# A second accumulator bank for the tail products, with every engine's list reordered

## Chip, cores and metric

The kernel runs on one core of a Trainium2 chip. The metric is device time in microseconds, the median of three runs. Five engines work side by side and are held together by semaphores only: TensorE (PE, matmuls and transposes), VectorE (DVE), ScalarE (ACT), GpSimd (POOL), and SyncE (SP), which only issues DMAs. Each of them takes its instructions strictly in the order of its own list.

## What is computed

A residual attention layer, then a residual feed-forward layer, on 128 sequences of 32 tokens with 256 features. Cut to what matters:

```python
a   = x @ W_base.T + lora(x, itok_B_0_3)             # one of 4 adapters per sequence
q, k, v = split(a @ W_qkv.T);  q, k = elu(q) + 1, elu(k) + 1
x1  = x + (q * cumsum(k * v) / (q * cumsum(k) + 1e-9)) @ W_out.T * 0.25
y   = x1 @ W2.T + lora(x1, itok_B_0_6)               # one of 8 adapters per sequence
g,u = split(quant(y) @ quant(W_gate_up).T)           # per-row 8-bit quantise and dequantise
out = x1 + quant(silu(g) * u) @ quant(W_down).T
```

## The kernel before, in words

The 4096 rows are worked in eight chunks of 512 columns (NCH = 8), numbered 0 to 7; a chunk has four row tiles of 128 (j = 0 to 3). Weights are folded and transposed in the first 20 us or so (`PREP`).

Each chunk n passes through these PE jobs. *Head*: `x_transposes` (two), `z_job`, then `qkv_job` k0, q0, v0, k1, q1, v1, in two alternating PSUM banks. *Tail*, the seven products of the list `TAIL`: `out_job` h0 and h1 (attention output for the two halves of the columns), `xa_job` (adapter input of layer two), `y_job` 0 and 1 (called y01 and y23), `x1k_job` 0 and 1 (x1 transposed back to rows, for the last residual). *Feed-forward*: `gate_up` and `down`, one each per row tile. Four chunks are in flight: in `step(n)` the head works on c[0] = n, `out`, `xa` and `y` on c[1] = n-1, `x1k` and `gate_up` on c[2] = n-2, `down` on c[3] = n-3. Each engine has three lists written out by hand: `start_up` (chunks 0 to 3), `step` (run for n = 4 and 5) and `finish` (chunks 6 and 7, where NCH-5 is chunk 3). SP has one list for all.

All tail products of a chunk share one PSUM bank, the third of `ps_front`. Before each, `tail_begin` makes PE wait until the product before it in `TAIL` has been read out: out0 and out1 by DVE's `x1_full` (L1901), xa by `za_mask` (L1837), y01 and y23 by ACT's `y_quantise` (L1035), x1k by ACT's `x1k_copy` (L1032). Only the last chunk has three banks (`LAST_BANK`). Another bank, `ps_hT`, serves weight preparation in the first 40 us, and then nothing until `hid_transposes` of chunks 6 and 7.

```python
i = TAIL.index(job)
s, per, c = TAIL_USER[TAIL[i - 1]]
wait(pe, s, (n if i >= 1 else n - 1) * per + c)
```

The quantised hidden rows reach `down` by a chain: ACT `hid_quantise` and `hid_whole` (L1174, writes `hw`), SP `hid_transpose` (L390, a DMA transpose of `hw`), PE `down`. The rows of y reach `gate_up` likewise: DVE `y_max`, `y_floor`, `y_recip`, ACT `y_quantise`, DVE `y_whole` (writes `yw`), SP `y_transpose` (L383), PE `gate_up`. x1 goes from DVE `x1_full` through ACT `x1_high` and POOL `x1_low` (L1497) into `xa`. `exp_of` is a Relu (L1110) and an Exp (L1112) on ACT; its last piece in a chunk, for q1, stands in the next step's list. `silu` needs one activation table, `exp_of` and `first_inverse` another, and `preload_act_table_set` swaps them: four times in `start_up` after the first load, four times a step.

Nearly every matmul and transpose is issued in a helper of one line (L488 for matmuls, L735 for `x1k`, L650 for `x_transposes`).

## Time and profile before

| | us |
|---|---|
| median of 3 runs (lowest, highest) | 306.67 (305.2, 306.9) |
| the profiled execution, by the clock of the runs | 306.25 |
| its span, first to last instruction | 304.5 |
| PE busy | 282.3 |
| DVE busy | 259.9 |
| ACT busy | 241.1 |
| POOL busy | 196.3 |

The profiled execution's own time is 1.75 us over its span, which is what lies before the first and after the last instruction. Sums on the trace are made against 306.25. An engine's busy time counts its instructions alone; the waits between them are its idle time, and the trace says for each who ended it.

### The profile page before, as it was taken

The page shows a single profiled execution, that of the slowest core. Times are in us where ns is not written, and L with a number is a line of the kernel's source. Part 1 is how long each engine was busy: PE and PEld are TensorE (multiplying, and loading weights), DVE is VectorE, ACT ScalarE, POOL GpSimd, SP SyncE. Part 2 cuts the span into 40 slices and gives each one's busy share as a digit, 9 for nine tenths or more (in the row PEclk, how much of TensorE's full clock was granted, in tenths as well). Part 3 has the DMA queues.
Part 4 walks back from the last instruction along what each step waited for, and adds up shares of the span by engine and source line. Part 5 has one row for each costly group of instructions (what it writes and reads, how often), then busy time and mean ns, then how long its engine had stood idle before and what let it go on. Part 6 is the DMA issues. An engine that isn't in the chain of part 4 may idle for free. (4 is left out here: it accounts for less than half of the span.)

```text
span 304.5 us, 4851 instructions
## 1 busy us (share of the span) xinstructions
PE 282.3 (93%) x1529; PEld 212.0 (70%) x1529; DVE 259.9 (85%) x406; ACT 241.1 (79%) x391; POOL 196.3 (64%) x185
## 2 busy tenths in 40 slices
PE   8989889899999999998999899799899999799984
PEld 4867668687677767766876678578677677478552
DVE  3497789798899979996999699967989998977996
ACT  1635774575879889999999998789889999976972
POOL 1008539957494497568748863945893997687391
PEclk9999999999999999999999999999999999999999
DMA  7955000163301134511126020631101521322222
GB/s 224 350 126 173 1 0 2 36 199 96 71 0 32 31 53 112 72 34 43 45 60 165 2 52 1 121 77 38 26 2 36 139 46 43 69 62 65 66 70 87
DMA packets 48866, 22.27 MB, mean 73 GB/s; under 512 B 36221, under 2 KB 48458, under 8 KB 48842
## 3 DMA queue, kind: packets, MB, share of 16 engines
q1 hardware_dynamic: 48762, 21.91, 29.2%
q8 instruction: 12, 0.20, 0.3%
q14 instruction: 12, 0.10, 0.1%
q10 hardware_dynamic: 80, 0.07, 0.1%
HBM read 9.84 MB, written 4.20 MB: 46 GB/s over the span
## 5 line engine op out<-in xcount | busy, mean ns | idle before, releaser
L1504 POOL TENSOR_TENSOR shared<-shared 128x704 f32<-128x704 f32 x31 | 53.0, 1723 | 20.3 <-ACT shared L1148 20.2
L1952 DVE TENSOR_TENSOR shared<-sw_b,ps_gu 128x1408 f32<-128x1408 f32 x30 | 48.4, 1612 | 4.2 <-PE ps_gu L488 2.8
L488 PE MATMUL ps_front<-xT_hi,Wc_hi 128*128 128x512 f32 x96 | 42.5, 442 | 0.8 <-DVE kphi L1861 0.8
L488 PE MATMUL ps_gu<-W1T,shared 128*128 128x512 bf16 x180 | 40.6, 362 | 2.5 <-DMA shared<-yw 1.3
L488 PE MATMUL ps_front<-xT_hi,Wc_lo 128*128 128x512 f32 x96 | 37.9, 395 | 0.0
L488 PE MATMUL ps_front<-xT_lo,Wc_hi 128*128 128x512 f32 x96 | 37.9, 394 | 0.0
L1493 POOL TENSOR_TENSOR attn<-rcp,num 128x512 f32<-128x512 f32 x16 | 23.1, 1446 | 22.9 <-DVE rcp L1894 22.7
L1486 POOL TENSOR_TENSOR num<-qphi,kvsum 128x512 f32<-128x512 f32 x16 | 24.2, 1515 | 13.7 <-DVE kvsum L1883 11.8
L1148 ACT ACTIVATE shared<-shared,ymax 128x704 f32<-128x704 f32 x32 | 28.0, 879 | 6.1 <-DVE shared L1952 5.5
L488 PE MATMUL ps_front<-attn,WoT 128*128 128x256 f32 x128 | 30.8, 383 | 1.9 <-DVE x1f L1901 1.6
L488 PEld LDWEIGHTS ps_gu<-W1T,shared 128*128 128x128 bf16 x180 | 16.2, 97 | 23.0 <-issue 4.8
L1035 ACT ACTIVATE shared<-shared,magic,hquant 128x704 f32<-128x704 f32 x30 | 28.6, 966 | 0.3
L1529 POOL TENSOR_TENSOR shared<-shared 128x256 f32<-128x256 f32 x28 | 24.1, 867 | 7.2 <-DVE shared L2033 6.9
L488 PEld LDWEIGHTS ps_front<-attn,WoT 128*128 128x128 f32 x128 | 23.5, 190 | 7.0 <-DVE x1f L1901 2.7
L488 PE MATMUL ps_dn<-WdT,shared 128*128 128x256 bf16 x180 | 24.7, 273 | 3.0 <-DMA shared<-hw 1.9
L1486 POOL TENSOR_TENSOR den<-qphi,ksum 128x512 f32<-128x512 f32 x16 | 21.7, 1356 | 5.7 <-DVE ksum L1871 5.0
L1497 POOL TENSOR_TENSOR x1T_lo<-x1f,x1T_hi 128x512 fp32r<-128x512 f32 x16 | 21.0, 1317 | 4.6 <-ACT x1T_hi L1032 4.5
L488 PE MATMUL ps_front<-W2T_hi,x1T_hi 128*128 128x256 f32 x64 | 22.1, 346 | 2.0 <-ACT shared L1035 1.0
L1970 DVE TENSOR_REDUCE hmax<-shared 128x2 f32<-128x1408 f32 x14 | 22.6, 1611 | 0.9 <-POOL shared L1504 0.8
L488 PEld LDWEIGHTS ps_dn<-WdT,shared 128*128 128x128 bf16 x180 | 16.3, 98 | 9.6 <-DMA shared<-hw 3.1
L488 PEld LDWEIGHTS ps_front<-xT_hi,Wc_hi 128*128 128x128 f32 x96 | 18.1, 188 | 6.3 <-DVE kphi L1861 2.0
L1871 DVE TENSOR_TENSOR_SCAN ksum<-keep,kphi 128x512 f32<-128x512 f32 x16 | 21.4, 1335 | 1.1 <-ACT kphi L1116 1.1
(201 smaller groups left out, 761.1 us busy)
## 6 DMA issues: line engine op xcount, KB each, us to landing
x_in<-in_x_dram SPq DMA_DIRECT2D x8, 512.0 KB, 5.4
out_dram<-shared SPq DMA_DIRECT2D x32, 128.0 KB, 1.9
shared<-in_L_ffn_w_gate_up_dram SPq DMA_DIRECT2D x1, 1408.0 KB, 9.1
shared<-in_L_attn_W_qkv_dram SPq DMA_DIRECT2D x3, 256.0 KB, 4.9
shared<-in_L_ffn_w_down_dram SPq DMA_DIRECT2D x1, 704.0 KB, 10.1
sw_b<-scale_dram SPq DMA_DIRECT2D x1, 704.0 KB, 3.9
shared<-hw SPq DMA_TRANSPOSE x24, 2.8
shared<-in_L_cond_Wt_dram SPq DMA_DIRECT2D x1, 256.0 KB, 3.5
```

The costliest lines, as they stand in the source:

```text
L488: return nc.tensor.matmul(o, lhsT, rhs, start=start, stop=stop)
L1035: return nc.scalar.activation(o, i, ACT.Identity, bias=magic[:], scale=recip)
L1148: nc.scalar.activation(gu[:, j, 0:F], gu[:, j, 0:F], ACT.Silu, scale=ymax[b][:, j:j + 1]).then_inc(s_sil, 1)
L1486: nc.gpsimd.tensor_tensor(o[:, k, :], qphi[:, k, :], total[:, k, :], ALU.mult).then_inc(s_dn_num, 1)
L1493: nc.gpsimd.tensor_tensor(attn[:, k, :], rcp[:, k, :], num[:, k, :], ALU.mult).then_inc(s_attn, 1)
L1497: nc.gpsimd.tensor_tensor(x1T[1][:, :, half(h)], x1f[:, :, half(h)], x1T[0][:, :, half(h)].bitcast(F32), ALU.subtract).then_inc(s_x1T, 1)
L1504: nc.gpsimd.tensor_tensor(gu[:, j, F:F2], gu[:, j, F:F2], gu[:, j, 0:F], ALU.mult).then_inc(s_hid, 1)
L1529: nc.gpsimd.tensor_tensor(fin[j][:], dn_s[j % 2][:], x1k[b][:, j, :], ALU.add).then_inc(s_fin, 1)
L1871: V.tensor_tensor_scan(ksum[:, k, :], keep[:], kphi[:, k, :], 0.0, ALU.mult, ALU.add).then_inc(s_sum, 1)
L1952: V.tensor_tensor(gu[:, j, :], sw_b[:], gu_bank(m, j)[:, 0:F2], ALU.mult).then_inc(s_gu, 1)
L1970: V.tensor_reduce(hmax2[b][:, c, 0], gu[:, c, F:F2], AX_X, ALU.max, apply_absolute_value=True).then_inc(s_hstat, 1)
```

## The change

While a chunk is not the last, the products at odd places of `TAIL` (out1, y01, x1k01) go to `ps_hT`, those at even places (out0, xa, y23, x1k23) stay where they were. A product now waits for the one two places earlier in its chunk; the first two wait for x1k23 and x1k01 of the chunk before (in chunk 0 for `A2T`, the last user of that bank in the preparation). The first `hid_transposes` of chunk 6 waits, in addition, for the copy of that chunk's x1k01. The lists of all five engines are reordered; the instructions are the same, but for six more table swaps in ACT's `start_up`. The core of it, with `...` where lines are left out:

```diff
         def tail_bank(n, job):
+            if not final(n) and TAIL.index(job) % 2 == 1:
+                return ps_hT[:]
...
                     i = TAIL.index(job)
-                    s, per, c = TAIL_USER[TAIL[i - 1]]
-                    wait(pe, s, (n if i >= 1 else n - 1) * per + c)
+                    if i >= 2:
+                        s, per, c = TAIL_USER[TAIL[i - 2]]
+                        pe.wait_ge(s, n * per + c)
+                    elif n == 0:
+                        prepared(pe, "A2T")
+                    else:
+                        s, per, c = TAIL_USER[("x1k23", "x1k01")[i]]
+                        pe.wait_ge(s, (n - 1) * per + c)
...
                 if j == 0:
                     pe.wait_ge(s_dconst, 9)
+                    pe.wait_ge(s_x1k, 2 * (NCH - 2) + 1)
```

SP's list, at the stores of chunk 1:

```diff
                 y_transpose(2, 0, 1)
                 store(0, 1)
+                store(1, 1)
+                load_x(5, 1)
+                store(1, 0)
+                store(0, 3)
                 hid_transpose(1, 2)
```

PE, `start_up` (first hunk), `step` (second), `finish` (the rest):

```diff
                 bp_product()
-                z_job(0, 0)
                 g_product(0)
                 qkv_transposes(2)
+                z_job(0, 0)
                 base_product(2)
...
                 gate_up(c[2], p[2], 0)
                 down(c[3], 0)
-                x1k_job(c[2], p[2], 0)
                 x_transposes(c[0], p[0], 0)
                 x_transposes(c[0], p[0], 1)
+                x1k_job(c[2], p[2], 0)
                 down(c[3], 1)
-                x1k_job(c[2], p[2], 1)
                 gate_up(c[2], p[2], 1)
                 z_job(c[0], p[0])
+                x1k_job(c[2], p[2], 1)
                 gate_up(c[2], p[2], 2)
...
                 out_job(c[1], 0)
                 out_job(c[1], 1)
                 gate_up(c[2], p[2], 3)
                 qkv_job(c[0], p[0], "v0")
+                qkv_job(c[0], p[0], "k1")
                 xa_job(c[1], p[1])
-                qkv_job(c[0], p[0], "k1")
+                down(c[3], 2)
                 y_job(c[1], p[1], 0)
-                down(c[3], 2)
...
                 gate_up(NCH - 4, 0, 0)
-                down(NCH - 5, 1)
                 x1k_job(NCH - 4, 0, 1)
...
                 out_job(NCH - 3, 0)
+                out_job(NCH - 3, 1)
                 qkv_job(NCH - 2, 0, "v0")
                 qkv_job(NCH - 2, 0, "k1")
                 qkv_job(NCH - 2, 0, "q1")
-                out_job(NCH - 3, 1)
                 gate_up(NCH - 4, 0, 3)
+                xa_job(NCH - 3, 1)
+                down(NCH - 5, 1)
                 qkv_job(NCH - 2, 0, "v1")
                 x_transposes(NCH - 1, 1, 0)
-                xa_job(NCH - 3, 1)
+                y_job(NCH - 3, 1, 0)
                 x_transposes(NCH - 1, 1, 1)
-                y_job(NCH - 3, 1, 0)
...
                 y_job(NCH - 2, 0, 0)
+                y_job(NCH - 2, 0, 1)
                 qkv_job(NCH - 1, 1, "v1")
                 down(NCH - 4, 3)
-                y_job(NCH - 2, 0, 1)
                 gate_up(NCH - 2, 0, 0)
                 x1k_job(NCH - 2, 0, 0)
...
-                keep_busy(5)
                 hid_transposes(NCH - 1, 1)
...
                 down(NCH - 1, 3)
+                keep_busy(5)
```

ACT, `start_up` (first hunk: the silus of chunk 0; two more swaps stand among those of chunk 1) and `step`:

```diff
                 nc.scalar.preload_act_table_set("silu_and_others")
                 silu(0, 0, 0)
+                nc.scalar.preload_act_table_set("natural_log_exp_and_others")
+                exp_of(2, 0, "k1")
+                nc.scalar.preload_act_table_set("silu_and_others")
+                silu(0, 0, 1)
+                nc.scalar.preload_act_table_set("natural_log_exp_and_others")
+                exp_of(2, 0, "q1")
...
+                nc.scalar.preload_act_table_set("silu_and_others")
                 silu(0, 0, 2)
...
+                exp_of(c[1], p[1], "q1")
                 hid_whole(c[3], 0)
                 hid_quantise(c[3], 1)
-                exp_of(c[1], p[1], "q1")
+                hid_factor(c[3], 1)
                 hid_whole(c[3], 1)
```

## Rows read from the trace of the kernel before

**Rows 1.** The page, busy time of each engine: us, share of span, instructions.

```profile
PE 282.3 (93%) x1529; PEld 212.0 (70%) x1529; DVE 259.9 (85%) x406; ACT 241.1 (79%) x391; POOL 196.3 (64%) x185
```

**Rows 2.** Whom PE waited for: us in total, times, longest us.

```profile
PE ps_front L488 <- DVE x1f L1901: 1.6, 2, 0.8
...
PE ps_front L735 <- ACT shared L1035: 1.1, 1, 1.1
...
PE ps_front L488 <- ACT shared L1035: 1.0, 2, 0.6
...
PE ps_front L735 <- ACT shared L1032: 0.2, 1, 0.2
```

**Rows 3.** PE's timeline, out0 and out1 of chunk 4: start, us, instruction, idle before.

```profile
171.95 1.89 PE L488 MATMUL ps_front<-attn,WoT 128*128 128x256 f32 x8
174.63 1.99 PE L488 MATMUL ps_front<-attn,WoT 128*128 128x256 f32 x8 [0.78 <-DVE x1f L1901]
```

**Rows 4.** PE's timeline, chunks 3 and 5: a down, then out0, out1, xa, y01.

```profile
197.51 0.83 PE L488 MATMUL ps_dn<-WdT,shared 128*128 128x256 bf16 x6 [1.57 <-DMA shared<-hw]
...
206.15 1.89 PE L488 MATMUL ps_front<-attn,WoT 128*128 128x256 f32 x8
...
213.47 1.89 PE L488 MATMUL ps_front<-attn,WoT 128*128 128x256 f32 x8
...
219.90 0.48 PE L488 MATMUL ps_front<-x1T_hi,A2T_hi 128*128 128x512 f32 x1 [1.05 <-POOL x1T_lo L1497]
...
222.42 0.36 PE L488 MATMUL ps_front<-W2T_hi,x1T_hi 128*128 128x256 f32 x1 [0.44 <-DVE shared L1837]
```

**Rows 5.** PE's timeline, base_product(2) of the preparation.

```profile
18.40 1.97 PE L488 MATMUL ps_gu<-shared 128*128 128x256 f32 x8 [0.78 <-ACT shared L1047]
```

**Rows 6.** ACT's timeline, the copy of BP in the preparation.

```profile
14.02 0.39 ACT L1047 ACTIVATE shared<-ps_gu 128x256 f32<-128x256 f32 x1 [1.02 <-PE ps_gu L488]
```

**Rows 7.** PE's timeline, first gate_up and x1k01 of chunk 6.

```profile
261.16 1.36 PE L488 MATMUL ps_gu<-W1T,shared 128*128 128x512 bf16 x6 [0.78 <-DMA shared<-yw]
263.61 0.66 PE L735 MATMUL ps_front<-ident,x1f 128*128 128x128 f32 x4 [1.09 <-ACT shared L1035]
```

**Rows 8.** ACT's timeline, hid_whole and exp_of for q1 at the turn of a step.

```profile
155.15 0.87 ACT L1174 ACTIVATE hw<-shared,unmagic 128x704 bf16<-128x704 f32 x1
...
156.79 0.58 ACT L1110 ACTIVATE qphi<-ps_front 128x512 f32<-128x512 f32 x1
157.40 0.63 ACT L1112 ACTIVATE qphi<-qphi 128x512 f32<-128x512 f32 x1
```

**Rows 9.** SP's timeline, hid_transpose of two rows of chunk 2.

```profile
157.04 3.00 SPq L390 DMA_TRANSPOSE shared<-hw  x2
```

**Rows 10.** The page, DMA issues: count and median us from issue to landing.

```profile
shared<-hw SPq DMA_TRANSPOSE x24, 2.8
```

**Rows 11.** PE's timeline, the down that reads the first of these.

```profile
160.31 0.82 PE L488 MATMUL ps_dn<-WdT,shared 128*128 128x256 bf16 x6
```

**Rows 12.** ACT's timeline, a silu, a table swap, the next activation.

```profile
114.60 0.88 ACT L1148 ACTIVATE shared<-shared,ymax 128x704 f32<-128x704 f32 x1 [1.16 <-DVE shared L1952]
115.50 1.28 ACT L1274 ACT_TABLE_LOAD   x1
116.80 0.72 ACT L1120 ACTIVATE lnd<-den,eps 128x512 f32<-128x512 f32 x1
```

**Rows 13.** Windows: stretch, us, busy (count) of PE, PEld, DVE, ACT, POOL, clock, DMA.

```profile
70.00:118.00 48.00, 46.20 (x242) 33.92 (x241) 42.73 (x61) 38.89 (x61) 33.43 (x26) 1.00 0.23 44
118.00:191.00 73.00, 69.79 (x380) 53.11 (x378) 64.90 (x95) 68.84 (x112) 47.99 (x43) 1.00 0.27 59
191.00:230.00 39.00, 35.94 (x195) 27.84 (x194) 33.75 (x50) 33.69 (x55) 29.82 (x25) 1.00 0.24 50
230.00:262.00 32.00, 30.77 (x162) 22.29 (x162) 30.32 (x43) 30.95 (x48) 24.03 (x21) 1.00 0.31 72
```

**Rows 14.** Windows, PE's last jobs.

```profile
296.00:300.00 4.00, 3.29 (x32) 2.25 (x30) 3.86 (x10) 2.91 (x4) 1.93 (x5) 1.00 0.12 37
```

More of the change, by code:

```diff
@@ L395, in start_up @@
                 load_x(1, 1)
+                spread_scales()
                 w1_transpose(0)
@@ L1609, in step @@
                 c, p = chunks(n, b)
+                phi_q(c[0], 0)
+                residual(c[3], p[3], 1)
                 hidden(c[2], 2)
```

723 lines of the change are left out of this document (357 added, 366 removed).

## The prediction

> **What bounds the kernel now.** Read the busy times first, then whom PE waited for, then PE's timeline around the longest waits, and last the windows of ACT. PE is busy 282.3 of 304.5 us [rows 1]: it is the bound, and a change can win little more than its 22 us of idle time, part of which lies ahead of the first matmul and behind the last. So the question is which of PE's waits go, and what PE meets next. The waits by releaser [rows 2] hold one family that belongs to the tail bank: out1 waiting for x1_full of out0 (1.6 in two), y23 waiting for y_quantise of y01 (1.0 in two), x1k01 waiting for y_quantise of y23 (1.1), x1k23 waiting for the copy of x1k01 (0.2): 3.9 us in six waits. The other waits that matter are data that come late [rows 4, 5, 7].
>
> DVE is busy 85% and ACT 79% of the span [rows 1], but that mixes an idle beginning with full stretches: ACT has 9.1 us free of 48 between 70 and 118, 4.2 of 73 up to 191, 5.3 of 39 up to 230, and 1.0 of 32 up to 262 [rows 13]. From 118 on ACT is nearly as full as PE, and cannot run ahead far. This limits what PE can keep.
>
> **Part one, the bank.** Out1 of chunk 4 could follow out0 at once: out0 starts at 171.95, out1 at 174.63 after 0.78 idle, and takes 1.99 in place of 1.89 [rows 3], so a wait costs 0.1 more for the restart. Six waits: 3.9 + 6 x 0.1 = 4.5 us. With two banks out1 needs only the copy of the chunk before's x1k01, which stands nine jobs ahead of it in the step. y23 needs xa's reader, which y01 waited for already. Not all of the last pair goes: x1k01 of chunk 6 started 2.45 us after its gate_up (263.61 against 261.16), 1.09 of it wait [rows 7]. Now x1k01 goes at once, but x1k23 follows right behind and needs the y_quantise that x1k01 needed before. ACT still has a table swap, first_inverse, hid_quantise and hid_whole around it, so I leave 0.6 of that wait standing: gain 3.9. The bounds are 3.2 (that wait stays whole) and 4.5. The added wait of `hid_transposes` is covered: it comes after most of chunk 6's gate_ups and chunk 7's out, xa and y, while the copy it asks for follows x1k01 by one activation. Nothing used `ps_hT` between, so no other product is pushed back.
>
> **Part two, PE's order in `finish`.** `down` of chunk 3, row 1, waited 1.57 for the DMA of its hidden rows [rows 4]; it moves from 197.51 to behind xa of chunk 5, which stood at 219.90: some 20 us more for the DMA, gain 1.6. Out1 of chunk 5 moves from behind v0, k1, q1 to right behind out0, 213.47 - 206.15 - 1.89 = 5.4 us sooner; xa moves ahead of only two jobs, v1 and one x_transposes. The 1.05 wait of xa for `x1_low` goes: 1.1 with the restart. y01 then has `down`, v1 and a transpose between itself and xa, in place of one transpose, and its 0.44 wait goes too. Sum 3.1, all from [rows 4]; bounds 1.6 (x1 late all the same) and 3.1.
>
> Against it: gate_up of chunk 6 waited 0.78 for its rows of y [rows 7]. Y01 and y23 now stand together ahead of v1 and one `down`, where v1 and that `down` stood between them: the distance from y01 to gate_up is as before, but ACT and DVE have less room, and PE comes sooner. I charge 0.3; bounds 0 and 0.8 (the wait doubles).
>
> **Part three, the preparation.** z_job moves behind the transposes of qkvT2, which covers the 0.78 wait of base_product(2) for ACT's copy [rows 5]. But z_job covered the copy of BP, which ACT makes in 0.39 as soon as the product has ended [rows 6]; g_product(0) now stands directly behind and has to wait for it, with two hand-overs about 0.6. I take 0; bounds -0.8 and +0.6. POOL quantises the weights later, so `w1_transpose` comes later too; its reader, the first gate_up, stands behind the whole head of chunk 1, and I charge nothing.
>
> **Part four, exp_of ahead of hid_whole.** At the turn of each step ACT now makes q1's Relu and Exp, 0.58 + 0.63 = 1.2 us [rows 8], before hid_whole of row 0. SP issued that row's transpose at 157.04 [rows 9], held up by work ahead of it in its queue; 2.8 us to landing [rows 10] give 159.8, and `down` started at 160.31 without a wait [rows 11]. The slack is 0.5, so 0.7 is lost. This happens at three turns (steps 4 and 5, and `finish`, which begins alike): 2.1 us. The bounds are 0 (SP's queue would have held the transpose anyway, and PE is late by as much elsewhere) and 3.6 (no slack).
>
> SP's list puts store(1,1) ahead of load_x(5) and hid_transpose(1,2). That store waits for a residual which POOL takes up behind `phi_q` of step 4, and `phi_q` needs `elu_q`. `phi_q` now opens POOL's step, and `hidden` of c[2] and `x1_low` of c[1] queue behind it, so xa would be late as well. Behind the store wait load_x(5), two more stores, and the transpose for `down` of chunk 1, row 2. `elu_q` has moved up in DVE's list to directly behind `elu_k`, past six instructions with a `hid_max` and a `gu_scale` among them, which covers it; I charge 0 and keep 2.8 (one transpose to landing) as the bound. Moves within POOL's and DVE's lists otherwise shift work of engines with 15 to 36% idle and go with this bound. `keep_busy(5)` at the end is 0.7 us of PE behind the last `down`, hidden under DVE's and SP's last work. Without it ahead of the last four hidden transposes PE has a further 0.7 idle there; the granted clock was 1.00 from 296 to 300 with 0.71 of 4 us idle [rows 14], and I charge 0.
>
> **Part five, six more table swaps.** A swap takes 1.28, begins 0.02 after the silu's end and is followed 0.02 later by the next activation [rows 12]: 6 x 1.28 = 7.7 us more of ACT, all between the silus of chunks 0 and 1, inside 70 to 118. ACT had 9.1 idle there [rows 13], which leaves 1.4 of 48. That is a share of 3%, as between 230 and 262 (1.05 of 32, 3.3%); between 118 and 191 it was 5.8% (4.2 of 73). At 3.3% of 48 ACT would need 1.6, at 5.8% 2.8: it runs over by 0.2 to 1.4. I take 1.0, for its waits here are for DVE, PE and POOL in turn and will not all vanish. Bounds are 0 and 7.7 (all on the path).
>
> The Trainium skill, "ScalarE: Activation LUTs", section "What ACT_TABLE_LOAD costs", gives 1.28 us for a load as well, but adds a drain of about 1.38, 2.66 us for each switch. The trace shows no such drain: the next activation starts 0.02 us after the load [rows 12]. By the page the six would be an estimated 16.0 us, 6.9 more than ACT had free, and the sum below would end near 308.5.
>
> **Sum.** -3.9 (bank) - 3.1 (finish) + 0.3 + 0 + 2.1 + 1.0 = -3.6. From 306.25, the profiled execution's own time: 302.65, say 302.7. The median of the runs is 0.4 higher, so the forecast is 1.3% under it. Changes within 0.5%, 1.5 us, cannot be told from none here: the three runs before spread over 1.7 us.
>
> **Rivals.**
> *More goes than I count* (chance 0.14): the charges of parts four and five come to nothing, since the new lists fit the new times: -7.0 + 0.3 = -6.7, 299.6, and other small waits of PE may go with them. For it: PE idles in nearly every stretch [rows 13]. Against it: ACT would have to be idle 3% or less for 190 us.
> *ACT keeps the pace* (0.19): between 118 and 262 ACT's idle share stays 7% (10.5 of 144), since it waits for other engines in a ring. Then PE's gains there, and the charge of part four with them, turn into other waits for rows of y and of the hidden product. What is left is the bank's gain in chunks 1, 2 and 6 [rows 2]: 1.0 + 1.1 + 0.2 + 0.4 for restarts - 0.6 = 2.1, less 0.3 and 1.4: -0.4, 305.9, no change. For it speaks ACT's filling [rows 13]; against it that half of its idle there is in one stretch, 191 to 230, where PE's own waits were.
> *The swaps are not covered* (0.13, the slower case): the one mechanism is ACT's list between 72 and 118. A swap stands before a silu that waits for DVE's `gu_scale`, and after it an exp that PE's k1 or q1 wait on; if ACT's old idle time stays where it was, the 7.7 come on top: -3.6 - 1.0 + 7.7 = +3.1, 309.4. It decides from 4.6 uncovered on: there the time is as before, and from about 6.5 it is slower by over 0.5%.
> *Each swap drains* (0.02): doubled to 15.4 [rows 12], less 9.1: 6.3 in place of 1.0, 308.0. Nothing in the trace speaks for it.
>
> **From these to the numbers.** My forecast, 300.5 to 305, holds 0.52. Faster by over 0.5%, under 305.1: 0.52 + 0.14 + 0.02 of the second rival = 0.68. Within: the other 0.17 of it and 0.02 for the drain = 0.19; slower, over 308.2: 0.13. The range takes the second rival in and most of the first: 298.0 to 308.0.
>
> **What the profile after would show.** Out1 follows out0 without a wait in steps 4 and 5; no wait of the four kinds of [rows 2] but one short one for x1k23 of chunk 6. No wait at `down` of chunk 3, row 1, nor at xa of chunk 5. Short waits for `hw` at each step's first `down`. ACT between 70 and 118 busy over 46 of its us, with 28 table loads in all. Wrong it would be if PE's idle time reappears as waits for `hw` and `yw` (ACT behind), or if the work that took the 48 us from 70 to 118 takes longer: then the swaps were on the path.

## The result, and the profile after

The changed kernel takes 304.15 us (median of 9 runs, 303.09 to 304.98) against 306.26 for the kernel before beside it: ratio 0.9943 [0.9919, 0.9967]. Timed a second time it took 303.15 against 305.80, ratio 0.9924 [0.9893, 0.9955]. By the ratios it is 1.7 to 2.3 us faster (2.1 and 2.65 by the medians); the forecast was a gain of 3.6, and the two profiled executions differ by 2.84 (303.41 against 306.25). A ratio here compares runs of both kernels taken in turn, with disturbed runs left out, and so need not be the quotient of two medians; where a gain or a loss is given in us below, it is worked out from the ratio.

The page after, busy times, in answer to [rows 1]:

```profile
PE 281.0 (93%) x1529; PEld 212.1 (70%) x1529; DVE 258.4 (86%) x406; ACT 247.4 (82%) x397; POOL 194.9 (65%) x185
```

The span is 301.6, so 20.6 us of PE's are idle, 22.2 before. Of the 2.9 us that the span lost, 1.6 are idle time and 1.3 busy time: a matmul that follows without a pause is shorter, as out1 below (1.89, 1.99 in [rows 3]), though that this makes up the whole 1.3 is not shown. Whom PE waited for after, in answer to [rows 2] (total, times, longest):

```profile
PE ps_gu L490 <- DMA shared<-yw: 3.4, 3, 1.5
PE ps_dn L490 <- DVE shared L2048: 2.1, 3, 0.9
PE ps_dn L490 <- DMA shared<-hw: 2.0, 2, 1.7
...
PE ps_hT L490 <- DVE shared L1852: 1.1, 2, 0.9
...
PE ps_front L743 <- ACT shared L1044: 1.0, 2, 0.8
```

The tail bank's family is down from 3.9 us in six waits to 1.0 in two, both at x1k23 (L743 is now the line of `x1k`). In its place stand other waits: for rows of y (1.3 in two waits before), and `down` waiting for DVE's read of its bank (1.1 in two). The line with ps_hT is y01 waiting for `za_mask`, whose result it reads; a bank cannot remove that (0.9 in two before). PE's timeline after (start, us, instruction, idle before), the places of [rows 3], [rows 4] and [rows 7], and one more at the first line, gate_up of chunk 2, row 0:

```profile
125.60 1.36 PE L490 MATMUL ps_gu<-W1T,shared 128*128 128x512 bf16 x6 [1.47 <-DMA shared<-yw]
...
171.40 1.89 PE L490 MATMUL ps_front<-attn,WoT 128*128 128x256 f32 x8
173.13 1.89 PE L490 MATMUL ps_hT<-attn,WoT 128*128 128x256 f32 x8
...
194.06 0.83 PE L490 MATMUL ps_dn<-WdT,shared 128*128 128x256 bf16 x6 [1.72 <-DMA shared<-hw]
...
215.18 0.53 PE L490 MATMUL ps_front<-x1T_hi,A2T_hi 128*128 128x512 f32 x1
216.71 0.83 PE L490 MATMUL ps_dn<-WdT,shared 128*128 128x256 bf16 x6
...
258.64 1.36 PE L490 MATMUL ps_gu<-W1T,shared 128*128 128x512 bf16 x6 [1.19 <-DMA shared<-yw]
...
261.28 0.66 PE L743 MATMUL ps_front<-ident,x1f 128*128 128x128 f32 x4 [0.83 <-ACT shared L1044]
```

Out1 follows out0 at once. Xa of chunk 5 (215.18) and `down` of chunk 3, row 1 (216.71) have no wait left; `down` of row 0 (194.06) has one of 1.72, which is new. The windows after, in answer to [rows 13]:

```profile
70.00:118.00 48.00, 46.61 (x242) 35.09 (x242) 44.86 (x62) 45.44 (x65) 35.56 (x27) 1.00 0.16 35
118.00:191.00 73.00, 70.06 (x379) 53.20 (x378) 65.32 (x102) 68.12 (x114) 52.23 (x48) 1.00 0.27 65
191.00:230.00 39.00, 36.77 (x196) 28.08 (x195) 34.40 (x47) 35.80 (x59) 23.95 (x20) 1.00 0.32 59
230.00:262.00 32.00, 29.59 (x168) 22.05 (x167) 31.02 (x44) 29.97 (x48) 26.13 (x24) 1.00 0.27 63
```

Between 70 and 118 ACT works 45.44 of 48 us, 6.55 more than before, and PE not less than before. The lead by stage, from the starts of the same jobs in the two timelines:

| job | before | after | lead | in this stage | forecast for it |
|---|---|---|---|---|---|
| gate_up, chunk 2, row 0 | 125.53 | 125.60 | -0.07 | -0.07 | 0 (bank 1.0, swaps -1.0) |
| first job of `finish` | 192.62 | 191.31 | 1.31 | 1.38 | 0.4 (bank 1.8, exp_of -1.4) |
| gate_up, chunk 4, row 0 | 194.59 | 195.16 | -0.57 | -1.88 | -0.7 (exp_of) |
| gate_up, chunk 6, row 0 | 261.16 | 258.64 | 2.52 | 3.09 | |
| last `down` | 300.24 | 297.41 | 2.83 | 0.31 | 3.9 for this and the stage above |

A lead is lost and found again several times. The experiments ask what each part did.

### The profile page after: what moved, and what is told of

Its sections match the earlier page's. It is cut to its first block, busy times and chain, and to the rows that moved or that the text cites. A ratio compares the mean times of both kernels' runs of the same rounds, so it can differ in the third digit from the quotient of the medians.

```text
span 301.6 us, 4858 instructions
## 1 busy us (share of the span) xinstructions
PE 281.0 (93%) x1529; PEld 212.1 (70%) x1529; DVE 258.4 (86%) x406; ACT 247.4 (82%) x397; POOL 194.9 (65%) x185
## 4 chain that ended last, share of the span: by engine, by line
PE 51%; ACT 14%; DVE 14%; issue 11%; POOL 5%; DMA 4%; DVEq 0%; ACTq 0%; POOLq 0%
PE ps_front L490 29%; PE ps_gu L490 8%; PE ps_hT L490 6%; PE ps_dn L490 4%; DMA shared<-hw 3%; DVE shared L1967 2%; POOL shared L1519 2%; POOL x1T_lo L1512 2%; ACT shared L1157 2%; ACT shared L1044 2%; DVE shared L2048 1%; DVE lnd L1904 1%; PE ps_front L658 1%; ACT hw L1183 1%; ACT xT_hi L1041 1%
## 5 line engine op out<-in xcount | busy, mean ns | idle before, releaser
L1544 POOL TENSOR_TENSOR shared<-shared 128x256 f32<-128x256 f32 x28 | 22.0, 794 | 16.8 <-DVE shared L2048 15.5
L1501 POOL TENSOR_TENSOR num<-qphi,kvsum 128x512 f32<-128x512 f32 x16 | 23.4, 1464 | 12.3 <-DVE kvsum L1898 12.3
L1501 POOL TENSOR_TENSOR den<-qphi,ksum 128x512 f32<-128x512 f32 x16 | 22.8, 1428 | 8.9 <-DVE ksum L1886 8.6
L1512 POOL TENSOR_TENSOR x1T_lo<-x1f,x1T_hi 128x512 fp32r<-128x512 f32 x16 | 20.6, 1301 | 4.8 <-ACT x1T_hi L1041 4.8
L1477 POOL TENSOR_SCALAR shared<-shared,wrecip 128x256 f32<-128x256 f32 (+1 forms) x13 | 8.2, 642 | 23.0 <-DVE wrecip L1797 23.0
L1898 DVE TENSOR_TENSOR_SCAN kvsum<-keep,kv 128x512 f32<-128x512 f32 x16 | 21.2, 1328 | 0.1
L490 PEld LDWEIGHTS ps_front<-xT_lo,Wc_hi 128*128 128x128 f32 x96 | 18.0, 188 | 4.4
```

The lines of the kernel that those rows point to most:

```text
L490: return nc.tensor.matmul(o, lhsT, rhs, start=start, stop=stop)
L1501: nc.gpsimd.tensor_tensor(o[:, k, :], qphi[:, k, :], total[:, k, :], ALU.mult).then_inc(s_dn_num, 1)
L1512: nc.gpsimd.tensor_tensor(x1T[1][:, :, half(h)], x1f[:, :, half(h)], x1T[0][:, :, half(h)].bitcast(F32), ALU.subtract).then_inc(s_x1T, 1)
L1544: nc.gpsimd.tensor_tensor(fin[j][:], dn_s[j % 2][:], x1k[b][:, j, :], ALU.add).then_inc(s_fin, 1)
L1898: V.tensor_tensor_scan(kvsum[:, k, :], keep[:], kv[:, k, :], 0.0, ALU.mult, ALU.add).then_inc(s_sum, 1)
```

## The experiments

**The bank by itself.** The kernel before, with the second bank and its waits, and every list as it was:

```diff
         def tail_bank(n, job):
+            if not final(n) and TAIL.index(job) % 2 == 1:
+                return ps_hT[:]
...
+                    if i >= 2:
+                        s, per, c = TAIL_USER[TAIL[i - 2]]
+                        pe.wait_ge(s, n * per + c)
...
+                    pe.wait_ge(s_x1k, 2 * (NCH - 2) + 1)
```

> The kernel before with the second bank and its waits alone; every list as it was. My theory (the bank's gain is real and PE keeps most of it): the six waits for the product just before are gone, 3.9 us, and with what small waits for yw and hw take back the run ends 2 to 3.5 us under the kernel before, near 303. Rival (ACT keeps the pace, so the bank alone gives little and the new lists carry the gain): the same waits are gone, but as much turns up as waits for rows of y, hidden rows and gu_scale, and the time is within 1 us of the kernel before.

It took 306.49, ratio 1.0015 [0.9989, 1.0041]: nothing gained, with the waits gone. PE's timeline of this kernel shows why:

```profile
173.67 1.89 PE L490 MATMUL ps_hT<-attn,WoT 128*128 128x256 f32 x8
...
179.61 0.47 PE L490 MATMUL ps_front<-x1T_hi,A2T_hi 128*128 128x512 f32 x1 [1.00 <-POOL x1T_lo L1506]
...
262.44 0.60 PE L743 MATMUL ps_hT<-ident,x1f 128*128 128x128 f32 x4
...
264.80 1.35 PE L490 MATMUL ps_gu<-W1T,shared 128*128 128x512 bf16 x6 [1.11 <-DVE shared L1961]
```

Out1 starts 0.96 earlier than at 174.63 [rows 3], and xa, six us later, waits 1.00 for POOL's `x1_low`: x1 is no earlier, since it comes through DVE, ACT and POOL, which were not waiting for out1. DVE's timeline has `x1_full` of the second half at the same place, with no idle time ahead of it, in the kernel before (first line) and in this one:

```profile
176.77 0.68 DVE L1901 TENSOR_TENSOR x1f<-ps_front,xTf 128x512 f32<-128x512 f32 x1
...
176.76 0.68 DVE L1910 TENSOR_TENSOR x1f<-ps_hT,xTf 128x512 f32<-128x512 f32 x1
```

X1k01 of chunk 6 starts 1.17 earlier than at 263.61 [rows 7], and the next gate_up waits 1.11 for DVE's `gu_scale`. In both places the wait is waited out again at the next job that needs another engine. Over the whole trace, PE's waits for `x1_low` rise from 1.1 us to 3.1, those for `gu_scale` from 0.9 to 2.0 and those for rows of y from 1.3 to 1.8: 3.6 of the 3.9 are back.

**The lists of `finish`.** To this kernel the new `finish` of all engines is added, with SP's list as before up to there (first run), and then with the new order of SP from the turn on (second run):

```diff
                 hid_transpose(3, 0)
                 y_transpose(4, 0, 0)
-                hid_transpose(3, 1)
-                load_x(7, 1)
                 y_transpose(4, 0, 1)
+                load_x(7, 1)
                 store(2, 2)
...
+                hid_transpose(3, 1)
```

> The second bank with the lists of before in start_up and step, and the new lists in finish alone (all engines; SP's from hid_transpose of chunk 4, row 2, on). The bank alone was worth nothing, for every microsecond that out1 or x1k01 gained was waited out again within a few jobs, at xa for x1_low or at gate_up for gu_scale. My theory now: finish is where most of the change's gain is made, for there the products that follow have been given room too: 1.2 to 2.5 us under the kernel before (303.5 to 305). Rival: the gain needs the lead that the step's new list hands on, and finish alone gives under 0.7 us.

> As the earlier kernel with finish's lists alone on top of the second bank, with the seam mended: SP's entries from the transpose of rows of y of chunk 4 on now stand in the order that the new finish wants (that kernel lost 10.9 at one gate_up because SP held the second half of chunk 4's rows of y behind a transpose of hidden rows that the new finish makes late). My theory: finish is where most of the change's gain is made; 1 to 2.5 us under the kernel before. Rival: without the lead and the order that the new step hands on, finish alone gives under 0.7 us or loses.

The first took 320.55 (ratio 1.0498 [1.0458, 1.0538]): SP held `y_transpose(4, 0, 1)` behind `hid_transpose(3, 1)`, whose rows the new ACT list makes later. PE's waits by releaser, in that run:

```profile
PE ps_gu L490 <- DMA shared<-yw: 15.1, 5, 10.9
```

The second took 305.69, ratio 0.9978 [0.9944, 1.0012]. By the ratio bank and `finish` together are worth 0.7 us, between 1.7 and -0.4; the twelve executions spread from 302.67, the profiled one, to 308.66. The reverse, the changed kernel with the old `finish` and SP's new list, meets the same seam from the other side:

```diff
-                x1k_job(NCH - 4, 0, 0)
-                x_transposes(NCH - 2, 0, 0)
...
+                down(NCH - 5, 1)
...
-                xa_job(NCH - 3, 1)
-                down(NCH - 5, 1)
```

> The kernel after with finish's lists of before (SP's up to hid_transpose of chunk 4, row 2, as after). My theory: the steps' new lists keep 0.8 to 1.3 us by the turn into finish, and the old finish keeps that or loses it at xa of chunk 5 and at gate_up of chunk 6: 305 to 306, most of the gain gone. Rival: the steps' lists carry the gain, 304 to 304.6.

321.95, ratio 1.0545 [1.0509, 1.0582], with this in PE's timeline:

```profile
204.99 1.46 PE L490 MATMUL ps_dn<-WdT,shared 128*128 128x256 bf16 x6 [7.74 <-DMA shared<-hw]
```

It says what a fault in SP's queue costs, and not what `finish` is worth. The traces say more. From the first gate_up of chunk 4 to the first of chunk 6 PE takes 66.6 us with the old list in the kernel before and in the one with the bank alone, where a `down` waits 1.57 or so for late hidden rows. It takes 65.0 with the same list in two runs told below whose trace has no such wait (the kernel before made longer, and the one with six idle loads), and 62.8 to 64.1 in all 14 traces that have the new list without the fault in SP's queue. From there to the last `down` it is 39.1 before and 38.8 after. So the new order of `finish` wins about 1.5 us between these two gate_ups and little behind them, and the late rows are another matter.

**The lists of `start_up`.** The changed kernel with the old `start_up` on every engine (and so without the six swaps):

```diff
                 bp_product()
+                z_job(0, 0)
...
-                nc.scalar.preload_act_table_set("natural_log_exp_and_others")
-                exp_of(2, 0, "k1")
-                nc.scalar.preload_act_table_set("silu_and_others")
                 silu(0, 0, 1)
```

> The kernel after with start_up's lists of before on all engines (four table swaps there in place of ten, the old order of the preparation; SP's first 18 entries as before). My theory: all that start_up's lists gain is gone again at the first gate_up of chunk 2, so that this kernel is within 0.8 us of the kernel after, and its ACT is less busy between 70 and 118 (38 to 40 us in place of 45.4). Rival one, the swaps are on the path: it is 0.8 to 1.5 us faster than the kernel after. Rival two, start_up's lists give the step its lead: it is 1 us slower or more.

306.0, ratio 1.0031 [1.0, 1.0062]: as slow as the kernel before. One wait carries it, in PE's timeline, at the seam between the old list and the new step, and the windows (us, then busy and count of PE, PEld, DVE, ACT, POOL, then the granted clock) show what follows it:

```profile
139.03 0.50 PE L490 MATMUL ps_front<-zs,G_hi 128*128 128x512 f32 x1 [2.89 <-DVE zs L1865]
```

```profile
140.00:142.00 2.00, 2.00 (x6) 1.57 (x6) 1.22 (x3) 1.73 (x3) 2.00 (x3) 0.51 0.00 0
142.00:144.00 2.00, 2.00 (x7) 1.61 (x7) 0.49 (x1) 1.09 (x2) 0.34 (x1) 0.64 0.00 0
```

After the 2.89 us of waiting the granted clock is at the lower level, 1.2 of 2.4 GHz, for most of these 4 us, and 2 x 0.49 + 2 x 0.36 = 1.7 us of full speed are lost. In the windows shown of the kernels before and after it is 1.00. Not every execution falls: six whose mean clock was 0.999 or more took 304.60 to 305.53, six at 0.988 to 0.994 took 306.48 to 308.34. The lists are made for one another, so that neither `start_up` nor `finish` alone can be priced by an exchange of whole lists. With the old `start_up` the stretch between the two gate_ups is as short as in the changed kernel (63.5 in both).

**The swaps.** First three idle pairs of loads put into the kernel before, ahead of silu(0,1), silu(0,2) and silu(1,2):

```diff
                 silu(0, 0, 0)
+                nc.scalar.preload_act_table_set("natural_log_exp_and_others")
+                nc.scalar.preload_act_table_set("silu_and_others")
                 silu(0, 0, 1)
```

> The kernel before with six table loads added and nothing moved: a pair (to exp and back to silu) ahead of the second and the third silu of chunk 0 and ahead of the third of chunk 1. It is the price of 7.7 us of table loads on ACT by itself. My prediction's part five: ACT's idle time there covers most, 0 to 2 us slower than the kernel before, with 1.0 the likeliest. Rival (not covered): ACT's idle time is tied to other engines and stays, 4 to 7.7 us slower.

309.61, ratio 1.0124 [1.0081, 1.0168]: 3.8 us for six loads (chunk and row in the brackets). Two lines of PE's timeline, y23 of chunk 1 and y23 of chunk 2, where it waited 0.64 and 0.37 before ([rows 2], the group of two), and the window behind the second:

```profile
95.14 0.39 PE L488 MATMUL ps_front<-W2T_hi,x1T_hi 128*128 128x256 f32 x1 [1.39 <-ACT shared L1035]
...
124.83 0.39 PE L488 MATMUL ps_front<-W2T_hi,x1T_hi 128*128 128x256 f32 x1 [1.90 <-ACT shared L1035]
```

```profile
126.00:128.00 2.00, 2.00 (x10) 1.82 (x9) 2.00 (x4) 2.00 (x3) 0.65 (x1) 0.50 0.00 0
128.00:130.00 2.00, 2.00 (x11) 1.37 (x10) 1.67 (x6) 1.97 (x4) 0.92 (x1) 0.68 0.64 127
```

ACT is late with `y_quantise`, the single tail bank passes that on to PE (2.3 us more in these two waits), and behind the second the clock is low here (2 x 0.50 + 2 x 0.32 = 1.6 us lost). The clock is not the main part: three executions with it at 1.00 took 308.61 to 309.26, three at 0.991 or 0.992 took 309.96 to 310.52. Then the reverse, the changed kernel without the six loads, everything else in its place; the silus of chunks 0 and 1 run as Identity, so the sigmoid is left out of them:

```diff
+                f = ACT.Identity if isinstance(m, int) and m <= 1 else ACT.Silu
...
-                nc.scalar.preload_act_table_set("silu_and_others")
                 silu(0, 0, 1)
-                nc.scalar.preload_act_table_set("natural_log_exp_and_others")
                 exp_of(2, 0, "q1")
```

> The kernel after with every list as it is, but the six added table loads taken out in place. So that no table is needed there, the silus of chunks 0 and 1 are computed as a plain scaling (Identity in place of Silu: the sigmoid is left out, the instruction has the same shape), and the four loads that stay load the exp table. It is what the six cost in the new order, with nothing moved. Theory S: ACT is on the path between 100 and 126 there; the wait of 1.47 at the first gate_up of chunk 2 goes, and the run is 1 to 3 us faster than the kernel after (300.2 to 302.2). Rival (the six stand in ACT's idle time, and the wait is made by something else): under 0.5 us.

304.19, ratio 0.9952 [0.9926, 0.9978]: no faster than with them. The window of 70 to 118 and two lines of ACT's timeline:

```profile
70.00:118.00 48.00, 45.88 (x236) 34.37 (x235) 44.97 (x58) 37.58 (x60) 35.73 (x27) 1.00 0.16 37
```

```profile
76.80 0.88 ACT L1158 ACTIVATE shared<-shared,ymax 128x704 f32<-128x704 f32 x1 [1.60 <-DVE shared L1962]
...
80.11 0.72 ACT L1129 ACTIVATE lnd<-den,eps 128x512 f32<-128x512 f32 x1 [1.28 <-POOL den L1496]
```

ACT does 7.86 us less work and is idle instead, waiting for DVE and POOL where the loads had stood. So the six are free in sum where they are, and cost 3.8 in another order with one bank. Not only ACT's idle time pays for them: without them gate_up of chunk 2 waits 0.39 for its rows in place of 1.47, but starts no sooner (125.68), since in this trace the first load of x came 0.4 later and PE waited 1.10 for `kv` at 86.30 in place of 0.34. DVE was behind there because its `newton_factor` ran beside POOL (last part of this document). They are not free in any number. Three runs take out the pair around exp_of(3, k1), with exp_of behind the silus: with DVE's `elu_k` in a poor place, with that mended, and mended with `hid_whole` first (below). One run adds a pair between silu(1,0) and silu(1,1):

```diff
                 silu(1, 1, 1)
-                nc.scalar.preload_act_table_set("natural_log_exp_and_others")
-                exp_of(3, 1, "k1")
-                nc.scalar.preload_act_table_set("silu_and_others")
                 silu(1, 1, 2)
```

> The kernel after without the added pair of loads in chunk 1: exp_of for k1 of chunk 3 behind the four silus, where the kernel before had it, and elu_k that reads it one place later on DVE. ACT saves 2.6 us just ahead of the rows of y for chunk 2. My theory: the wait of 1.47 at the first gate_up of chunk 2 falls under 0.6, and the run ends 0.5 to 1.2 us under the kernel after. Rival: PE then waits for elu_k or the copy of k1 at the last jobs of chunk 3's head, or gate_up of chunk 1 for its silus, and the time is the same or longer.

> As the kernel with one pair of loads less in chunk 1, but with DVE's elu_k for k1 of chunk 3 moved further back, to behind hid_floor of chunk 1's second half, near where the kernel before had it: in the first try DVE sat 3.53 in front of elu_k until ACT came to the exp. Theory S (the swaps stand on the path in chunks 0 to 2 and each costs what ACT is behind): the wait of 1.47 at the first gate_up of chunk 2 falls to 0.4 to 1.0, and the time is 0.3 to 1 us under the kernel after. Rival: the pair is what lets k1 be ready in time in the new order, and the time is the same or longer.

> That, and hid_whole ahead of exp_of at the three turns as well. Theory: the two are independent; hid_whole first gave nothing by its median, so this is where the kernel with one pair less is, within 0.5 us; it is the candidate for a version that beats both. Rival: freed of the wait at gate_up of chunk 2, PE reaches the turns earlier and hid_whole first gains 0.3 to 1 us more.

> The kernel after with one more pair of table loads, moved by nothing else, between the first and second silu of chunk 1: 2.56 us more on ACT. Theory S: ACT is on the path there in the new order too, and nearly all of it shows: the wait at the first gate_up of chunk 2 grows from 1.47 to about 4, and the run is 1.8 to 2.6 us slower than the kernel after. Rival (ACT's idle time covers swaps, as my prediction's part five had it): under 0.6 us.

They took 307.84 (1.0061 [1.0027, 1.0095]), 304.50 (0.9971 [0.9950, 0.9991]), 305.10 (1.0007 [0.9976, 1.0038]) and 307.36 (1.0046 [1.0012, 1.0081]). In the first DVE's `elu_k` stands in front of other work and waits 3.53 for ACT's exp. The last, PE's timeline (down of chunk 0, row 2; gate_up of chunk 2, row 0) and ACT's around the added loads:

```profile
123.24 0.83 PE L490 MATMUL ps_dn<-WdT,shared 128*128 128x256 bf16 x6 [2.08 <-DMA shared<-hw]
...
129.40 2.53 PE L490 MATMUL ps_gu<-W1T,shared 128*128 128x512 bf16 x6 [2.73 <-DMA shared<-yw]
```

```profile
110.08 1.28 ACT L1283 ACT_TABLE_LOAD   x1
111.37 1.28 ACT L1284 ACT_TABLE_LOAD   x1
```

Two loads, 1.29 apart, make ACT 2.6 late, PE finds neither hidden rows nor rows of y, and the gate_up behind the two waits takes 2.53 in place of 1.36: the granted clock is 0.50 between 130 and 132. By the ratios it is 3.7 us slower than the changed kernel on the same chip ((1.0046 - 0.9924) x 305.80); the four executions with the clock at 1.00 took 305.47 to 307.19, the eight below it 305.77 to 311.03. The slack was used up by the six. Another version is without the six, with the silus of chunks 0 and 1 in groups and their neighbours moved (a first order of these lists left the engines waiting for one another in a ring, and gave no time):

```diff
-                nc.scalar.preload_act_table_set("silu_and_others")
-                silu(0, 0, 0)
-                nc.scalar.preload_act_table_set("natural_log_exp_and_others")
                 exp_of(2, 0, "k1")
...
-                first_inverse(2, 0)
-                x1_high(1, 0)
+                nc.scalar.preload_act_table_set("silu_and_others")
+                silu(0, 0, 0)
```

> The kernel after with the silus of chunks 0 and 1 grouped again, so that the six added table loads are gone; x1_high of chunk 1 stands between those silus and first_inverse of chunk 2 behind them, and two DVE steps that would otherwise be waited for in a ring go one place later. My theory: the swaps are what makes the first gate_up of chunk 2 wait 1.47 for its row of y; without them that wait is under 0.7 and the run ends 0.5 to 1.5 us under the kernel after, 302.7 to 303.7. Rival: the swaps buy as much as they cost, since without them exp for k1 and q1 waits behind silus or the silus behind exp, and PE waits in its place: no change within 0.5 us, or slower.

314.79, ratio 1.0304 [1.0260, 1.0348]. DVE, in its timeline, stands 3.65 us at one instruction, with `kv` behind it, and PE then waits 4.95 for `kv`:

```profile
87.85 1.28 DVE L1898 SCALAR_TENSOR_TENSOR lnd<-den,rcp 128x512 f32<-128x512 f32 x1 [3.65 <-ACT rcp L1131]
```

**The wait of 1.72, and the 1.57 before.** Before [rows 4] and after, the timeline has a `down` of chunk 3 waiting for the DMA of its rows: row 1 before, row 0 after. The DMA view of the kernel after, 190 to 192 (queue: packets, MB, share of 16 engines; then issues and us to landing):

```profile
q8 instruction: 1, 0.02, 4.8%
...
shared<-hw SPq DMA_TRANSPOSE x1, 4.4
shared<-yw SPq DMA_TRANSPOSE x1, 3.8
```

A packet of instructions is fetched while the transposes are in flight, and they land after 4.4 and 3.8 us in place of the median 2.8 [rows 10]. The kernel before has the same at 193 to 196.5 (4.5 and 4.6 us, the second beside a load of x as well). To test it, PE's list is made longer ahead of this place by waits that are met already, so that the fetch falls elsewhere: 96 pairs in the kernel before, 48 in the changed one.

```diff
+                if spare[0] > 0:
+                    spare[0] -= 1
+                    pe.wait_ge(s_dconst, 1)
+                    pe.wait_ge(s_dconst, 1)
```

> The kernel before, its lists as they are, with 96 such pairs of satisfied waits at the head of step 5, so that the fetch that was at 195.2 comes near 186. Theory F: the wait of 1.57 at down of chunk 3, row 1, which my prediction took for a transpose that comes too late for its place in the list, was that fetch, and is gone with no list changed; the transpose lands after 2.7 to 2.8 in place of 4.5. The time is 0 to 1.5 us under the kernel before, less if a fetch now meets the rows of y for chunk 6 at 258 to 261. Theory A: the wait stays at 1.3 to 1.9.

> The kernel after, with 48 pairs of waits that are already satisfied in PE's list in step 5, one pair ahead of each of its first 48 matmuls. They ask for nothing; they make PE's instruction stream longer, so that the 16,384-byte instruction fetches behind them come some 4 to 5 us earlier: the one at 190.8 near 186, the ones at 240.9 and 266.5 near 236 and 262. Theory F: the transpose of hidden rows for the first down of chunk 3 landed 4.4 us after its issue because that fetch went through the same DMA engines; now it lands after 2.7 to 2.8, the wait of 1.72 at this down is under 0.3, and the run ends 0.7 to 1.7 us under the kernel after. Theory A (my prediction's part four): the transpose is late because ACT makes exp_of for q1 ahead of hid_whole; nothing of that changes here, the wait stays at 1.5 to 1.9 and the time within 0.5 us, or the added waits cost something.

They took 307.05 (1.0037 [1.0006, 1.0068]) and 304.67 (0.9954 [0.9926, 0.9982]). The waits vanish with no list reordered. The first line is the `down` of chunk 3, row 1, in the kernel before made longer; then, of the changed kernel made longer, the DMA view at the place, 191.8 to 195 (no instruction packet in it), and PE's timeline:

```profile
197.34 0.81 PE L494 MATMUL ps_dn<-WdT,shared 128*128 128x256 bf16 x6
```

```profile
q1 hardware_dynamic: 1188, 0.30, 47.5%
...
shared<-hw SPq DMA_TRANSPOSE x1, 2.8
shared<-yw SPq DMA_TRANSPOSE x1, 2.5
```

```profile
150.70 0.83 PE L496 MATMUL ps_dn<-WdT,shared 128*128 128x256 bf16 x6 [1.96 <-DMA shared<-hw]
...
194.77 0.83 PE L496 MATMUL ps_dn<-WdT,shared 128*128 128x256 bf16 x6
```

But the time is no better. In the changed kernel made longer the fetch, at 148.2, now meets two other transposes, issued at 144.8 and 146.3, which land after 5.8 and 5.1 us, and `down` waits 1.96 for the first. A load of x is in flight there too; beside it alone, in the changed kernel, the same two take 4.0 and 3.2. The kernel before made longer is even 1.1 us slower by the ratio: its `down` wins 1.6, but in its trace PE's first transposes start 1.1 later, and a fetch meets the rows of y of chunk 2 (3.9 us to landing). The profiles hold 12 packets of 16 KB in this queue a run (13 in the changed kernel made longer, which suggests that the queue is PE's); whether one falls on a transpose that PE needs is a matter of place. One of the runs above is explained by it in part: with the pair less and `hid_whole` first, gate_up of chunk 2, row 0, waits 2.85 for rows of y that took 4.1 us to land, with such a packet in the window, against 2.5 in the run with `hid_whole` first alone. The changed kernel was timed once more in these sessions, unchanged:

> The kernel after once more, nothing changed, beside the others: its time against theirs on one chip, and a second trace of it. Theory F: its instruction fetches fall a little otherwise in this execution, so the list of transposes that land late, and with it some of PE's waits for yw and hw (the 1.72 at the first down of chunk 3 first of all), is another one, while the waits that come from the lists (1.2 at the first gate_up of chunk 6, 0.8 for x1k23 of chunk 6) are the same to 0.1. Theory A: the 1.72 is there again.

It gave the second timing told above; the wait at 194 was 1.26, the transpose landing after 3.9 us. Counted over all 20 traces, from the start of the issue to landing, 441 transposes of hidden rows and of y had neither a packet of instructions nor a load in flight beside them, and took 2.72 to 2.80 us (hidden rows) and 2.43 to 2.50 (y), every one. Of 125 beside a 16 KB packet and no load, 82 took over 3.2, up to 5.2; of 94 beside a load and no packet, 18 did, up to 4.2.

**The turns.** `hid_whole` of row 0 put back ahead of `exp_of` at the three turns:

```diff
-                exp_of(c[1], p[1], "q1")
                 hid_whole(c[3], 0)
                 hid_quantise(c[3], 1)
+                exp_of(c[1], p[1], "q1")
```

> The kernel after with hid_whole of c[3], row 0, ahead of exp_of for q1 again, at the two steps and in finish. My prediction's part four gave 0.7 for each turn, 2.1: then this is 1 to 2 us faster than the kernel after. Theory F (the long wait at the third turn was an instruction fetch, and the order cost only the 0.14 and 0.24 that the other two turns show): within 0.5 us of the kernel after, with the first down of chunks 1 and 2 free of waits.

303.44, ratio 0.9939 [0.9911, 0.9967], against 0.9943 and 0.9924. The wait at the first `down` of `finish` is gone, in an execution whose fetch fell later; the short ones at the first `down` of steps 4 and 5, which this order was expected to free, are still there (0.26 and 0.22). PE's timeline, gate_up of chunk 2, row 0, and of chunk 3, row 1, shows what came in its place:

```profile
124.89 1.36 PE L490 MATMUL ps_gu<-W1T,shared 128*128 128x512 bf16 x6 [0.87 <-DMA shared<-yw]
...
164.01 1.35 PE L490 MATMUL ps_gu<-W1T,shared 128*128 128x512 bf16 x6 [1.05 <-DVE shared L1967]
```

**The waits for rows of y.** The longest group after is 3.4 us of it. On top of the last run, ACT's `y_quantise(2,0)` and DVE's `y_whole(2,0)` are moved up; then the same for chunk 6, with x1k23 behind the next gate_up:

```diff
+                y_quantise(2, 0, 0)
                 first_inverse(3, 0)
...
-                x1k_job(NCH - 2, 0, 1)
                 gate_up(NCH - 2, 0, 1)
+                x1k_job(NCH - 2, 0, 1)
```

> The kernel after with hid_whole first at the three turns, and the rows of y for chunk 2 taken up sooner: ACT's y_quantise of its first half ahead of first_inverse of chunk 3, and DVE's y_whole of it right behind hid_max of chunk 1's second half. Taking the six loads out in place had bought nothing, so the wait of 1.47 at the first gate_up of chunk 2 is one of order, not of ACT's load. Theory O: the row is 1.5 to 2 us sooner, the wait falls under 0.4, the first down of chunk 1 does not take its place (hid_whole is first), and the run is 0.5 to 1.2 us under the kernel after. Rival: the lead is waited out again at the next job that needs ACT or DVE, as the bank's was, and the time is within 0.5 us.

> That, and the same for chunk 6: DVE's y_max, y_floor and y_recip ahead of elu_q and y_whole ahead of hid_max, and PE's x1k23 behind the second gate_up in place of ahead of it. Theory O: the waits of 1.2 at the first gate_up of chunk 6 and of 0.8 at x1k23 fall by 0.5 to 1 each, and the run is a further 0.5 to 1 us faster. Rival: gate_up's next row then waits for gu_scale, or the later jobs for hidden rows, and nothing is gained.

303.78 (0.9944 [0.9924, 0.9964]) and 306.47 (1.0032 [1.0012, 1.0052]). PE's timeline of the first, at the turn of step 4:

```profile
124.36 1.35 PE L490 MATMUL ps_gu<-W1T,shared 128*128 128x512 bf16 x6
126.60 0.83 PE L490 MATMUL ps_dn<-WdT,shared 128*128 128x256 bf16 x6 [0.88 <-DMA shared<-hw]
127.96 1.06 PE L658 MATMUL ps_front<-ident,x_in 128*128 128x128 f32 x8 [0.53 <-DVE qphi L1881]
```

The 1.47 is gone, gate_up starts 1.24 sooner, and within 4 us PE waits 0.88 for `down`'s rows and 0.53 for DVE. It is the bank's story once more. In the second, the first gate_up of chunk 6 starts without a wait, but the `down` ahead of it waits 2.05 for DVE's `down_scale` and the next gate_up 2.52 for `gu_scale`: DVE did the work of y first. Behind the 2.52 the granted clock is 0.50 (264 to 266), and all twelve executions have a mean clock of 0.994 or less. No version can be told to be faster than the changed kernel.

## Why the prediction was right or wrong

**The gain, and its size.** The sign was right; 3.6 was forecast, 1.7 to 2.3 measured by the ratios. The time lies in the range and in the likeliest case, 300.5 to 305, and that is luck: the largest term was worth nothing, and 3.1 of the 3.4 charged against the gain came to nothing too.

**Part one, the bank: the step that failed.** "Six waits: 3.9 + 6 x 0.1 = 4.5 us" took a wait that is removed for time that is won. All but 1.0 of those waits did go, as forecast, and by itself this is worth nothing (306.49 against 305.82). By [rows 1] it took PE for the bound, at 93%; PE is one member of a ring. The next job of PE that needs a result from DVE, ACT or POOL needs one that is made no earlier, and takes the time back 2 to 6 us later in the two places shown. That was the second rival's mechanism, given there for the stretch from 118 to 262 alone, and with chunks 1, 2 and 6 left whole; it holds in chunk 6 as well. Its premise held too: ACT's idle share between 118 and 262 is 7.0% after (10.1 of 144), 7.3% before. In the new lists k1 stands between out1 and xa, so that PE has work there which waits for nobody, and xa of chunk 4 comes without a wait. In `finish`, where more jobs stand between them, so does xa of chunk 5. That the bank gives room and the order of the jobs fills it is the reading that fits these traces; what the new lists would be worth without the bank was not tried.

**Part two, `finish`.** 3.1 for it, 3.9 with the bank's part and the loss at gate_up. From gate_up of chunk 4 on the profiled executions gain 3.4, and each wait named is gone. But the stretch starts from the 1.72 lost just ahead of it, and 1.57 of the term, `down` of row 1, was not the order's to win: the wait goes with the list unchanged when the fetch falls elsewhere, and in the changed kernel the fetch meets row 0 and takes 1.72 there. The rest of the term, 1.5 for xa and y01 of chunk 5, is what the traces give the new order: 65.0 without the late rows, 63.5 after. By the time with the bank alone, `finish` is worth 0.7 (between 1.7 and -0.4), which holds 1.5. "I charge 0.3" at gate_up of chunk 6 was right: 1.19 in place of 0.78, and the one wait left to x1k23, 0.83.

**Part three, the preparation.** Base_product waits no more, g_product waits 0.56 for the copy of BP as it should, and nothing is left by 125 us: 0, as taken.

**Part four, exp_of first: 2.1 too much.** The waits at the first `down` of steps 4 and 5 are 0.14 and 0.24 us; at the third turn it is 1.72, of which the late landing, 4.4 in place of 2.8, is 1.6. Putting `hid_whole` back wins nothing that can be told (0.9939 against 0.9943 and 0.9924), and leaves the short waits where they were. The lower bound, 0, was right; which of the two reasons given for it holds was not separated.

**Part five, six swaps: 1.0 too much.** ACT was idle enough (45.44 busy of 48, "over 46" forecast), and the swaps took the place of its waits for DVE and POOL. The slower rival gave 309.4 for the changed kernel; that six loads in the old lists came to 309.61 is no more than near it by chance, a loss of 3.8 there and of 3.1 here. There the mechanism was not quite the rival's; the two waits for the tail bank grew by 2.3, and a lower clock came on top in half of the executions.

**The sum.** -3.9 and +2.1 and +1.0 were all too large, and their errors nearly cancel: the bank by itself is worth 0, and the charges are 0. Of what the whole gains, 1.7 to 2.3, the traces put about 1.5 between the gate_ups of chunks 4 and 6, and 0.9 between the first gate_ups of chunks 2 and 3 (33.59 us before, 32.69 after). The drain rival is out: loads back to back start 1.29 apart.

**What stays open.** Which moves in the lists of steps 4 and 5 give the 1.38 there is not separated, nor what the bank adds to the new lists; `start_up` and `finish` could not be exchanged without faults at the seams.

## What to carry to other kernels

An engine at 93% busy need not be the bound: before a removed wait is counted as a gain, look at the next job behind it that needs another engine, and ask whether that engine starts sooner too. If not, the wait moves there, unless a job that waits for nobody can be put in between, and a second buffer by itself won nothing here. Work added to an engine is free as long as it falls into its own waits, and a wait for a single late transfer may be chance: look at what else moved on the queues before you credit an order with it.

## What the runs showed of the hardware

**Fetches of instructions delay transposes.** In the DMA view after, 4.8% of 16 engines for 2 us is 1.5 us of one DMA engine for a packet, and transposes in flight then land 1.3 to 1.7 us later (4.4, 3.8, 4.5 and 4.1 us, against 2.5 for y and 2.8 for hidden rows). A load of x does the same (4.0 and 3.2 us at 144.3 and 145.8 after), and the two add up (5.8 and 5.1). The Trainium skill, "DMA: Bandwidth & Descriptors", section "Queues, rings and completion order", says that a DMA engine goes round its queue rows one packet at a time; the rows agree with it, as a packet of 1.5 us on one engine would hold up a transfer that is spread over all of them by about as much; no run shows the order on an engine itself.

**The clock falls behind some long waits.** PE was granted the lower level, 1.2 GHz, after 2.89 us of waiting (0.51 and 0.64 in the two windows shown), after 1.90 (0.50 and 0.68), after 2.52 (0.50) and after 2.73 (0.50), where a gate_up took 2.53 in place of 1.36. Behind the 2.85 of one run and the 1.72 of the changed kernel it stayed at 1.00. Of one and the same kernel some executions fall and others do not: of the changed kernel's ten in the second timing, seven with a mean clock of 0.999 or more took 302.17 to 303.56, three at 0.993 or 0.994 took 304.02 to 304.92. Much of the spread between runs goes with it.

**DVE beside POOL.** Without the six loads POOL's `x1_low` starts before DVE's `newton_factor` and not behind it, and the latter takes 1.76 in place of 0.68. First the run without the loads, then the kernel after:

```profile
82.27 3.00 POOL L1507 TENSOR_TENSOR x1T_lo<-x1f,x1T_hi 128x512 fp32r<-128x512 f32 x2
...
82.35 1.76 DVE L1899 SCALAR_TENSOR_TENSOR lnd<-den,rcp 128x512 f32<-128x512 f32 x1
```

```profile
81.95 0.68 DVE L1904 SCALAR_TENSOR_TENSOR lnd<-den,rcp 128x512 f32<-128x512 f32 x1
...
82.43 2.62 POOL L1512 TENSOR_TENSOR x1T_lo<-x1f,x1T_hi 128x512 fp32r<-128x512 f32 x2 [0.45 <-ACT x1T_hi L1041]
```

Over the 20 traces `newton_factor` took 0.66 to 0.69 us in all 241 cases where POOL was idle at its start, and 0.88 to 1.76 in the 7 that began beside `x1_low`. The Trainium skill, "SBUF — State Buffer", section "Who interferes with whom", says that these two engines share a pair of ports under an exclusive lock, and the two pairs of rows agree.

**The first load.** In 15 of 20 profiled executions PE's first transposes waited 0.2 to 1.6 us for the first load of x, in those of before and after shown here they did not; that this is part of why the medians lie above the profiled times is likely and not shown.
